# Attention inside a fused layer: the unit-end work moved to later steps, the chunks placed by load, and part of two engines' work given to POOL

**Profile.** How to read it: one execution, slowest core, us unless ns; L and a number is a source line. 1 busy time by engine, 2 the same in 40 slices (tenths; PEclk the granted TensorE clock), 3 DMA queues, 4 the chain that set the end, 5 groups by cost and what they waited for, 6 DMA issues and landing times.

```text
span 5209.5 us, 66771 instructions; the slowest of 8 cores (5180.8 to 5209.5 us)
## 1 busy us (share of the span) xinstructions
PE 4361.3 (84%) x20186; PEld 1947.8 (37%) x20340; DVE 2780.1 (53%) x4527; ACT 1983.5 (38%) x2631; POOL 612.3 (12%) x608
## 2 busy tenths in 40 slices
PE   7983667768886887588886889998999989999897
PEld 3431323323332333233332334443444434444343
DVE  3774657757766775477877753226042251322341
ACT  4343536637755777366663441110011110111100
POOL 1442000000000000012221002110021110111100
PEclk9996878889998999799997999999999999999998
DMA  8775453253335333599995983222232212322132
GB/s 279 230 223 157 129 184 102 92 187 107 106 114 176 103 101 104 199 304 312 307 294 194 285 280 109 77 77 81 84 127 77 77 65 102 130 77 75 63 101 85
DMA packets 246316, 778.44 MB, mean 149 GB/s; under 512 B 27969, under 2 KB 79313, under 8 KB 236498
## 3 DMA queue, kind: packets, MB, share of 16 engines
q1 hardware_dynamic: 159346, 463.71, 27.8%
q10 hardware_dynamic: 59904, 218.13, 13.4%
q0 software_dynamic: 26720, 92.31, 4.8%
HBM read 673.37 MB, written 100.66 MB: 149 GB/s over the span
## 4 chain that ended last, share of the span: by engine, by line
PE 37%; DMA 9%; issue 5%; DVE 4%; ACT 1%; POOL 1%; DVEq 0%; SPq 0%; ACTq 0%; POOLq 0%
PE psG L942 13%; PE psU L950 13%; PE psD L986 11%; DMA wgu_tern<-wgu 3%; DMA h<-w_down 1%; DMA h<-w_gate 1%; DMA stg<-w_gate 1%; DVE wgu L1112 1%; DMA h<-w_up 1%; DVE wdq L1112 1%; ACT sgn L1006 1%; DVE h L1240 1%; DMA stg<-w_down 1%; POOL ssum L1056 1%; DVE sqc L1237 1%
## 5 line engine op out<-in xcount | busy, mean ns | idle before, releaser
L942 PE MATMUL psG<-xqTb,wgu 128*128 128x512 bf16 x4096 | 945.9, 385 | 86.3 <-DVE gtr L1196 71.0
L986 PE MATMUL psD<-wdq,h 128*128 128x512 fp8e4 x4096 | 927.6, 387 | 72.3 <-DVE h L1240 40.7
L950 PE MATMUL psU<-xqTb,wgu 128*128 128x512 bf16 x4096 | 929.1, 380 | 7.4 <-DVE h L1204 7.4
L711 DVE TENSOR_REDUCE mtp<-psA 128x1 f32<-128x512 f32 (+3 forms) x1280 | 729.4, 607 | 248.4 <-PE psA L508 135.9
L634 ACT ACTIVATE pT<-psS 128x1024 bf16<-128x1024 f32 (+3 forms) x640 | 556.7, 893 | 265.6 <-PE psS L528 104.0
L986 PEld LDWEIGHTS psD<-wdq,h 128*128 128x128 bf16 x4096 | 403.8, 99 | 600.4 <-issue 146.8
L942 PEld LDWEIGHTS psG<-xqTb,wgu 128*128 128x128 fp8e4 x4096 | 402.1, 99 | 597.5 <-issue 137.3
L1023 ACT ACTIVATE gtr<-gtr 128x512 f32<-128x512 f32 x256 | 161.1, 629 | 1140.3 <-DVE gtr L1196 1140.2
L950 PEld LDWEIGHTS psU<-xqTb,wgu 128*128 128x128 fp8e4 x4096 | 398.8, 98 | 501.5 <-issue 29.5
L148 ACT ACTIVATE pp_stg<-pp_stg 128x1024 f32<-128x1024 f32 x384 | 403.6, 1051 | 366.8 <-DMA pp_stg<-w_gate 241.1
L1056 POOL TENSOR_TENSOR ssum<-ssum,sqc 128x512 f32<-128x512 f32 x252 | 329.6, 1308 | 1436.2 <-ACT sqc L1014 1435.5
(11 more groups left out here) (163 smaller groups left out, 3978.2 us busy)
## 6 DMA issues: line engine op xcount, KB each, us to landing
wgu<-wgu_tern SPq DMA_DIRECT2D x192, 512.0 KB, 3.2
pp_stg<-w_gate ACTq DMA_DIRECT2D x128, 512.0 KB, 4.9
pp_stg<-w_up ACTq DMA_DIRECT2D x128, 512.0 KB, 3.8
pp_stg<-w_down ACTq DMA_DIRECT2D x128, 512.0 KB, 3.6
wdq<-wd_tern SPq DMA_DIRECT2D x96, 512.0 KB, 3.2
h<-w_down SPq DMA_DIRECT2D x68, 512.0 KB, 10.2
wgu_tern<-wgu POOLq DMA_DIRECT2D x64, 512.0 KB, 8.0
stg<-w_gate SPq DMA_DIRECT2D x62, 512.0 KB, 8.7
```

Of the source, the lines that this page charges most:

```text
L711: vector.tensor_reduce(mtp[u % 2][:, col:col + 1], psA[a % 2][:, 0:w], AX.X, OP.max).then_inc(a_ev, 1)
L942: t = tensor.matmul(psG[i % 2][:], wgu[i % 3][:, kc * 128:(kc + 1) * 128], xqv[:, kc], start=(kc == 0), stop=(kc == 15))
L950: t = tensor.matmul(psU[i % 2][:], wgu[i % 3][:, D + kc * 128:D + (kc + 1) * 128], xqv[:, kc], start=(kc == 0), stop=(kc == 15))
L986: t = tensor.matmul(psD[m][:], h2q(ht)[:, m * 128:(m + 1) * 128], wdq[J % 2][:, hh * 512:(hh + 1) * 512], start=(ht == 0), stop=(ht == NFH ...
```

**Timings so far.**

| what | value |
|---|---|
| time, median of 3 runs | 5213.22 us (5205.03 to 5265.87) |
| the profiled execution: its own time | 5211.03 us |
| its span, the slowest of 8 cores | 5209.5 us (the cores: 5180.8 to 5209.5) |
| busy, share of the span: TensorE | 4361.3 us, 84% |
| VectorE | 2780.1 us, 53% |
| ScalarE | 1983.5 us, 38% |
| POOL | 612.3 us, 12% |
| moved by DMA | 778.44 MB, mean 149 GB/s |

**Computes.**

```python
def attn(x):
    q, k, v = rope(heads(x @ Wq + bq)), rope(heads(x @ Wk + bk)), heads(x @ Wv + bv)
    scores = jnp.einsum('bhqd,bhkd->bhqk', q, repeat(k)) / scale
    scores = jnp.where(kpos > qpos, -jnp.inf, scores)
    attn = jax.nn.softmax(scores, axis=-1)
    return merge(jnp.einsum('bhqk,bhkd->bhqd', attn, repeat(v))) @ Wo + bo

def weight_quant(w):
    scale = 1.0 / jnp.clip(jnp.mean(jnp.abs(w)), 1e-05, None)
    return jnp.clip(jnp.round(w * scale), -1, 1) / scale

x = _layernorm(x + attn(x))
x = _layernorm(x + ffn(x))    # ffn: bitlinear(silu(bitlinear(x, w_gate)) * bitlinear(x, w_up), w_down)
```

**Patch.** The transposition of a unit's row maxima goes from the last chunk of the unit two ahead to the second step of the next unit, with the reduction and the negation of the maxima on VectorE at that unit's first step. The value matmuls of a step are issued one step later. The copying of psO and the Ln of the sums are at the second step, the Exp of the sums at the third. The chunks are dealt to the steps so that the first two steps get fewer. The normalization of the values moves from VectorE to POOL. 64 of the 384 pieces of |w| go to POOL, in blocks 1 to 3 (16, 16, 32), with loads of their own; POOL sums 2 max(w, 0) - w. The loads of ScalarE's pieces in this stage are issued by SyncE. Beside the output projection ScalarE has 4, 3, 3 and 3 pieces instead of 6 each, and none of the other pieces falls on the first three steps of a unit. In the output projection, the copy of the transposed rows goes ahead of the last pass of the next tile. Declarations of semaphores and unchanged lines are left out below.

```diff
-NPP, NPA = 384, 104
+
+NPP, NPA, NPQ = 384, 104, 64
...
-    NST = NPP + 32
+    NST = NPP + 32 - NPQ
 
     def stage_load(eng, i):
 
         if i >= 2:
             eng.wait_ge(pp_red, i - 1)
         src = pp_src(i) if i < NPA else wo_h.ap()[i - NPA] if i < NPA + 32 else pp_src(i - 32)
-        eng.dma_start(out=pp_stg[i % 2][:], in_=src).then_inc(d_pp[i % 2], 16)
+        eng.dma_start(out=pp_stg[i % 2][:], in_=src).then_inc(d_pp[i % 2] if i < NPA else d_ps[i % 2], 16)
+
+    def stage_wait(scalar, i):
+        if i < NPA:
+            scalar.wait_ge(d_pp[i % 2], 16 * (i // 2 + 1))
+        else:
+            scalar.wait_ge(d_ps[i % 2], 16 * ((i - NPA) // 2 + 1))
...
+    qacc = sb(bst, "qacc", [128, 512], F32)
...
-    BESIDE_WO = 24
+    BESIDE_WO = [4, 3, 3, 3]
+
+    def pieces_by(g, u, kt):
+
+        s = step0(u) + (kt + 1 if kt > 2 else 0)
+        if g == 0:
+            return s // 2
+        return 32 + sum(BESIDE_WO) * g + (NST - NPA - 32 - 4 * sum(BESIDE_WO)) * (s - 64) // (STEPS - 64)
+
+    def pool_pieces(g):
+
+        return 16 * sum(POOL_PIECES[:g])
...
+
+    OTHER = [1, 4]
+
+    def chunk_step(u, n, j):
+
+        total, done = n + sum(OTHER), 0
+        for kt in range(nst(u)):
+            done += OTHER[kt] if kt < 2 else 0
+            if done + j + 1 <= (kt + 1) * total / nst(u) + 0.5 or kt == nst(u) - 1:
+                return kt
+
     def chunks(u, kt):
 
-        n = na(u + 2) + 1 if u + 2 < NU else 0
-        return range(kt * n // nst(u), (kt + 1) * n // nst(u))
+        n = na(u + 2) if u + 2 < NU else 0
+        out = [(u + 2, j) for j in range(n) if chunk_step(u, n, j) == kt]
+        if kt == 1 and 1 <= u < NU - 1:
+            out.insert(0, (u + 1, na(u + 1)))
+        return out
+
+
+    POOL_PIECES = [0, 1, 1, 2]
...
+            if u == 0:
+                stage_loads(sync, 0, 2)
...
             if p == 3 and g > 0:
                 b_block_end(sync, g - 1)
+            if u >= 3:
+                unit_loads(sync, u - 3)
+        for u in range(NU - 3, NU):
+            unit_loads(sync, u)
...
+    def stage_loads(sync, k0, k1):
+        for k in range(k0, min(k1, NST - NPA)):
+            stage_load(sync, NPA + k)
+
+    def unit_loads(sync, u):
+
+        g = u // 16
+        k0 = pieces_by(g, u - 1, nst(u) - 1) if u % 16 else (pieces_by(g - 1, u - 1, nst(u - 1) - 1) + sum(BESIDE_WO)
+                                                             if u else 0)
+        stage_loads(sync, k0 + 2, pieces_by(g, u, nst(u) - 1) + 2)
...
             if m < 4:
+                k0 = pieces_by(g, 16 * g + 15, nst(16 * g) - 1) + sum(BESIDE_WO[:m])
+                stage_loads(sync, k0 + 2, k0 + BESIDE_WO[m] + 2)
                 sync.wait_ge(x2_d, 2 * gm + 1)
                 sync.dma_start(out=x2sp_h.ap()[gm * 128:(gm + 1) * 128, :], in_=z[gm % 2][:]).then_inc(d_x2[gm % 2], 16)
...
             for i, (u, kt) in enumerate(steps):
                 if i + 2 < len(steps):
                     score_step(*steps[i + 2])
-                for j in chunks(u, kt):
-                    max_chunk(u + 2, j)
-                value_step(u, kt)
+                for v, j in chunks(u, kt):
+                    max_chunk(v, j)
+                if i > 0:
+                    value_step(*steps[i - 1])
                 if g > 0 and i == 1:
                     input_transposes(g - 1, 3)
+            value_step(*steps[-1])
...
-        for i in range(NPA, NPA + 2):
-            stage_load(scalar, i)
...
             else:
                 pp_sum(scalar, i)
-            if i + 2 < NST:
-                stage_load(scalar, i + 2)
 
         def log_sums(u):
 
@@ -636,19 +690,18 @@
                                       AF.Exp).then_inc(e_d, 1)
                     if kt == 1 and u > 16 * g:
                         log_sums(u - 1)
+                    if kt == 2 and u > 16 * g:
                         invert_sums(u - 1)
-                    n = 32 * (s + 1) // 60 if s < 60 else \
-                        32 + BESIDE_WO * g + (NST - NPA - 32 - 4 * BESIDE_WO) * (s + 1 - 60) // (STEPS - 60)
-                    while k < n:
+                    for k in range(k, pieces_by(g, u, kt)):
                         staged(k)
-                        k += 1
+                    k = pieces_by(g, u, kt)
             log_sums(16 * g + 15)
...
                 gm = 4 * g + m
-                for _ in range(BESIDE_WO // 4):
+                for k in range(k, k + BESIDE_WO[m]):
                     staged(k)
-                    k += 1
+                k += 1
                 scalar.wait_ge(st_d, gm + 1)
                 scalar.sqrt(ln1[:, 16:18], ln1[:, 12:14]).then_inc(sq_q, 1)
...
+                if m == 0 and g > 0:
+                    scalar.wait_ge(pq_d, pool_pieces(g + 1))
                 scalar.activation(tqm[:], z[gm % 2][:], AF.Identity, bias=magc[:], scale=ln1[:, 20:21]).then_inc(tq_d, 1)
...
         gpsimd.memset(ones[:], 1.0).then_inc(b_ini, 1)
+        pown = Own(gpsimd, own_p)
+        pown.done(gpsimd.memset(qacc[:], 0.0))
+        tmp = xqt[:].bitcast(F32)
+
+        def piece_load(q):
+            if q >= 2:
+                gpsimd.wait_ge(pq_d, q - 1)
+            gpsimd.dma_start(out=tqm[:, (q % 2) * 1024:(q % 2 + 1) * 1024],
+                             in_=pp_src(NPP - NPQ + q)).then_inc(d_pq[q % 2], 16)
+
+        def piece_sum(q):
+
+            w = tqm[:, (q % 2) * 1024:(q % 2 + 1) * 1024]
+            gpsimd.wait_ge(d_pq[q % 2], 16 * (q // 2 + 1))
+            pown.done(gpsimd.tensor_scalar(tmp, w, 0.0, 2.0, OP.max, OP.mult))
+            pown.done(gpsimd.tensor_tensor(tmp, tmp, w, OP.subtract))
+            pown.done(gpsimd.tensor_tensor(qacc[:], qacc[:], tmp[:, 0:512], OP.add))
+            gpsimd.tensor_tensor(qacc[:], qacc[:], tmp[:, 512:1024], OP.add).then_inc(pq_d, 1)
+            gpsimd.wait_ge(pq_d, q + 1)
+
+        def normalize(u):
+            g, p = divmod(u, 16)
+            gpsimd.wait_ge(rc_d, u + 1)
+            gpsimd.wait_ge(u_ev, 2 * u + 2)
+            if p == 0 and g > 0:
+                gpsimd.wait_ge(wo_mm, 16 * g)
+            gpsimd.tensor_tensor(attn[:, p * 512:(p + 1) * 512], av[:], rec[:], OP.mult).then_inc(nrm_d, 1)
+
+        for g in range(NQB):
+            q1 = pool_pieces(g + 1)
+            if g > 0:
+                gpsimd.wait_ge(xq_d, 4 * g)
+                for q in range(pool_pieces(g), pool_pieces(g) + 2):
+                    piece_load(q)
+            for u in range(16 * g, 16 * g + 16):
+                if u > 16 * g:
+                    normalize(u - 1)
+                if u == 16 * g + 1 and g > 0:
+                    gpsimd.wait_ge(a_mm, PSA["x", g - 1, 3, 1] + 1)
+                q0 = pool_pieces(g) + POOL_PIECES[g] * 16 * (u - 16 * g - 1) // 14 if 16 * g < u < 16 * g + 15 else 0
+                qn = pool_pieces(g) + POOL_PIECES[g] * 16 * (u - 16 * g) // 14 if 16 * g < u < 16 * g + 15 else 0
+                for q in range(q0, qn):
+                    piece_sum(q)
+                    if q + 2 < q1:
+                        piece_load(q + 2)
+            normalize(16 * g + 15)
 
     def b_vector(vector):
         vown.done(vector.memset(e0col[:], 0.0))
...
-                    vector.wait_ge(a_mm, PSA["a", u - 1, na(u - 1)] + 1)
-                mv = mt[:].rearrange("p (t h c) -> p t h c", t=4, h=2)
-                vector.tensor_scalar(mv[:, :, 0:2, 0], mrow[u % 2][:].rearrange("p (t h) -> p t h", h=2),
-                                     -1.0, None, OP.mult).then_inc(mt_d, 1)
+
+        def row_maxima(u):
+            vector.wait_ge(a_ev, PSA["a", u, na(u) - 1] + 1)
+            vector.tensor_reduce(mrow[u % 2][:], mtp[u % 2][:].rearrange("p (m c) -> p m c", c=4)[:, :, 0:u // 16 + 1],
+                                 AX.X, OP.max).then_inc(mr_d, 1)
+
+        def minus_maxima(u):
+            vector.wait_ge(mr_d, u + 1)
+            if u >= 1:
+                vector.wait_ge(a_mm, PSA["a", u - 1, na(u - 1)] + 1)
+            mv = mt[:].rearrange("p (t h c) -> p t h c", t=4, h=2)
+            vector.tensor_scalar(mv[:, :, 0:2, 0], mrow[u % 2][:].rearrange("p (t h) -> p t h", h=2),
+                                 -1.0, None, OP.mult).then_inc(mt_d, 1)
 
         def take_values(u):
             vector.wait_ge(av_d, step0(u + 1) if u < 63 else STEPS)
...
-            g, p = divmod(u, 16)
-            vector.wait_ge(rc_d, u + 1)
-            vector.wait_ge(u_ev, 2 * u + 2)
-            if p == 0 and g > 0:
-                vector.wait_ge(wo_mm, 16 * g)
-            vector.tensor_tensor(attn[:, p * 512:(p + 1) * 512], av[:], rec[:], OP.mult).then_inc(nrm_d, 1)
 
...
+            if m > 0:
+                spread_input(g, m - 1)
             vector.wait_ge(tq_d, gm + 1)
             if gm >= 1:
                 vector.wait_ge(a_mm, PSA["x", (gm - 1) // 4, (gm - 1) % 4, 1] + 1)
+            if m == 0 and g > 0:
+                vector.wait_ge(pq_d, pool_pieces(g + 1))
```

(48 more changed lines are left out.)

**After the run.** Faster: a run takes 3.3% less time than it did.

The kernel after took 5043.63 us (median of 4 runs, 5029.07 to 5168.46), the kernel before 5239.55 us beside it (5205.03 to 5293.32). The ratio is 0.9673, 95% interval 0.9619 to 0.9727: 3.3% faster. Both medians hold runs in which one die ran at a lower clock; the ratio leaves those out. The profiled execution took 5029.07 us with a span of 5027.5 us on its slowest core.

A forecast was written before the change was run, and what follows sets the result against it. The prediction saw no engine full in the attention blocks and took waits as the limit. Gains of 100, 35 and 40 us sum to 175, about 5040, put at 5060 because waits overlap; range 4970 to 5180 us.

The forecast's parts named there:

- 135 us for the blocks: In the attention blocks: 100 us from waits at the seam between units plus 35 us from relieving VectorE and ScalarE.
- 40 us for the output projection: Output projection: 40 us gained from VectorE's 111.4 us wait for the square root, with fewer pieces and the spreading moved.
- 100 of the 154 us that TensorE waits for the maxima and the values: Seam between units in the attention blocks: moving maxima and values off it gains 100 us of TensorE's waits.
- 35 us for the relief of VectorE and ScalarE in the blocks: Attention blocks: VectorE loses the normalization, ScalarE 64 pieces (67 us) and issuing; counted as 35 us.
- POOL's pieces off the path, 7.8 us each: Attention blocks: a piece takes POOL 7.8 us; two per unit, about 16 of 29 us in the last block, cost nothing.
- the rival that POOL slows VectorE: Last three blocks: VectorE's 801 us grow by a fifth, adding 160 us, about 5370; slower by over 2% given 0.08.

**Why the prediction was right in its sum and wrong in its terms.**

The main cause of the gain, in two parts; the stretches are means over the cores. The projections, the stretches between two blocks of attention, are 97.2 us shorter (476.8 to 379.6), since the square root of the norm no longer stands behind six pieces on ScalarE: with nothing but 12 pieces for 24 in the old kernel they lost 92.0 us. The four blocks are 74.4 us shorter, and nearly all of it because TensorE's clock falls less often: the same matmuls kept TensorE busy for 967.7 us before and 895.1 after, and it stood idle for 274.1 and 272.2 us. With nothing but six matmuls that nobody uses, put into the gap at the old kernel's seam between two units, blocks 1 to 3 lost 36.6 of the 50.8 us that the change took from them. Block 0 is the exception: of its 23.6 us, 12.2 are TensorE's busy time and 11.4 its idle time, and it loses all of them again when the value matmuls go back to their own step and the copying of psO to a unit's first step (172.7 us against 169.7 before).

- The sum: 175 us, about 5040, put at 5060, with a range of 4970 to 5180. The sum of the stretches is 178.6 us (5192.3 to 5013.7) and the three runs that the ratio counts took 5029 to 5051 us. The sum was right by luck, since its terms missed and cancelled: 135 us for the blocks against 74.4, and 40 for the projections against 97.2.
- 40 us for the output projection. Mis-sized. Of VectorE's 111.4 us of wait for the root the prediction counted a third; it fell to 36.5 us, and TensorE's idle time in the projections from 189.1 to 103.5 us. With 12 pieces for 24 in the old kernel the wait fell by 90.6 us and the projections by 92.0, so nearly all of this wait was time on the path. Nor was the wait only six pieces of 1051 ns: each issued the load of the piece after next into one of two buffers, so that in one tile ScalarE sat 4.7 and 3.5 us idle for loads between pieces, the second time with VectorE already waiting. Taking three pieces away took their loads away too.
- 100 of the 154 us that TensorE waits for the maxima and the values. The step failed. The wait for the maxima did fall, 102.0 to 27.3 us, while that for the values rose, 52.4 to 64.2; together they fell by 62.9 us. But TensorE's idle time in blocks 1 to 3 did not fall (211.1 to 220.6 us), and a unit without any stretch at 1.2 GHz takes about as long as before (20.91 and 21.19 us in block 2). In their place stands TensorE's wait for the chunks' reductions, 59.4 us before and 141.2 after. What brought that wait is not shown: it was 64.7 us with the gap filled in the old kernel and 135.9 with the maxima put back at the end of the unit, so neither the clock nor the moved maxima made it alone. What the change did bring was the clock: 189.0 us at 1.2 GHz in blocks 1 to 3 became 39.9. That was no term of the sum, though the granted clock of 0.82, 0.92 and 0.91 stood in the windows of blocks 1 to 3 before.
- 35 us for the relief of VectorE and ScalarE in the blocks. Too much, as far as it was run. Of the 64 pieces that POOL took, 44 only made room for those that left the projections; ScalarE's steps had 184 pieces before and 164 after. All 64 put back cost 27.9 us, 0.44 us each, so that the 20 are worth some 9 us by an estimate from that. Halving VectorE's reductions, 88 us of its work in block 2, was worth 26 us there. What the normalization on POOL gave VectorE was not run by itself.
- POOL's pieces off the path, 7.8 us each, and the rival that POOL slows VectorE. The first was right, with 8.5 us for 7.8, and TensorE waited 1.1 us in all for POOL's normalized values. The rival did not come: VectorE's reduction of 128 x 512 took 687 ns before and 688 after. Over all cores after, 2850 such reductions that ran wholly beside a POOL pass took 687 ns, and 2484 beside an idle POOL 687 ns.

VectorE's reductions before, when POOL is idle in the blocks, then after, when it is busy for half to three quarters of them (groups of instructions by form, blocks 1 to 3), and, in a third view, POOL's passes after:

```profile
L711 DVE TENSOR_REDUCE mtp<-psA 128x1 f32<-128x512 f32 x870 | 562.2, 687 | 161.2 <-PE psA L508 135.9 <-PE psA L511 8.7 <-remote 5.5
```

```profile
L812 DVE TENSOR_REDUCE mtp<-psA 128x1 f32<-128x512 f32 x864 | 570.9, 688 | 130.0 <-PE psA L564 110.9 <-PE psA L567 11.3 <-DVE xqT_s L880 0.4
```

```profile
L750 POOL TENSOR_SCALAR xqt<-tqm 128x1024 f32<-128x1024 f32 x64 | 232.2, 3627 | 1.3 <-POOL qacc L753 0.7
L751 POOL TENSOR_TENSOR xqt<-xqt,tqm 128x1024 f32<-128x1024 f32 x64 | 150.3, 2348 | 9.5
L752 POOL TENSOR_TENSOR qacc<-qacc,xqt 128x512 f32<-128x512 f32 x64 | 81.1, 1267 | 9.8 <-POOL xqt L751 0.9
```

Left open: what sets the 21 us of a unit of block 2 at the full clock. TensorE is busy for 17.1 us of it, VectorE for 16.7 and ScalarE for 15.6; halving the reductions gave 1.6 us, and the pieces back on ScalarE cost 0.5. And what the place of the maxima alone is worth was not measured: put back under the later values it cost 100 us in blocks 1 to 3, because the last values then stand behind that wait. The new dealing of the chunks was not run by itself either.

**What to carry to other kernels.**

Where PEclk in a stretch is below 1, look for what TensorE waited for ahead of each fall before counting the wait itself: closing the gap can pay through the clock when the engines' own pace stays, and a few matmuls into a bank that is about to be overwritten test that in one edit (here 36.6 us). Work that "fits beside" a serial chain is not free when it stands in the same queue as a link of the chain: count its loads, not only its instructions. When three engines are near each other, compare the idle time of the whole stretch and not one wait: here two waits fell by 62.9 us and TensorE's idle time in the four blocks by 1.9. A wait at the end of a serial chain is another matter: the square root's came back nearly whole.

**What the runs showed of the hardware.**

- Gaps of about 1.6 us on TensorE, with a second of about 0.95 us behind them, were followed by falls of the granted clock to 0.5; with the first filled and the second left, one unit of 312 in blocks 1 to 3 met one, where 220 did before.
- A stretch at 1.2 GHz costs less than half of itself here: filling the gap took 163.7 us of it from blocks 1 to 3 (189.0 to 25.3) and they lost 36.6 us, 0.22 us for each, less whatever the added matmuls cost. Without that edit, in the kernel before, the units with a fall spent 5.45, 4.59 and 5.00 us at 1.2 GHz in blocks 1, 2 and 3 and were 2.19, 1.47 and 1.19 us longer by their medians: 0.40, 0.32 and 0.24. The Trainium skill, "TensorE: Matmul & The Clock Gate", section "HAM oscillation — how this bites in real kernels", reckons the throttled time times (1 - 1.2/2.4), which for 163.7 us would be an estimate of 82 us. The measurement does not agree and decides: TensorE was idle for a fifth to a quarter of these stretches before (block 2: busy 279.8 of 365 us), so that part of its slower matmuls may have fallen into time in which it would have waited; that was not measured.
- POOL's pass with one tensor as input and two operations (128 x 1024, maximum and product) took 3627 ns, the one with two inputs of the same width 2348 ns. The Trainium skill, "GPSIMD Engine Reference", section "4.1 Engine selection", has two-input operations at about twice VectorE's time, which agrees (normalization 1266 ns on POOL, 683 on VectorE). The same row of the Trainium skill has one-input operations at roughly line rate, which does not hold for this pass: VectorE's pass with two operations over 128 x 2048 took 1346 ns. One-input casts of 2048 columns on POOL took 1879 to 2081 ns, about half of the 4048 to 4051 ns of two inputs of that width.
